# Order loads of a gather issued without a wait between them, and the second layer's scalings divided between two engines

## The chip, the cores and the metric

The kernel runs on one core of a Trainium2 chip. The metric is the device time of one execution in microseconds; the median of three runs is given. The profile is of one execution of its own.

## The reference

A perceiver-like block on `x` (16 batches x 32 channels x 512 points, float32) with three parts. Cut to what matters here:

```python
def _get_graph_features(feats, inds_list, perm, W_lin, b_lin, k=10):     # B=16, N=512, C=32
    for inds in inds_list:                     # four orders of the points (two Morton, two Hilbert keys)
        neigh = gather(feats, inds)            # a window of 10 neighbours in that order
        gf = concatenate([broadcast(center), neigh - center])
    ...                                        # four heads of 32: softmax(q q^T / sqrt(32)) q over the window
    return out @ W_lin.T + b_lin

g1 = _get_graph_features(f0, inds_list, perm1, W_lin1, b_lin1)
feats1 = _lrelu(_instance_norm(einsum(W_conv1, g1))).max(axis=-1)
g2 = _get_graph_features(feats1, inds_list, perm2, W_lin2, b_lin2)
feats2 = _lrelu(_instance_norm(einsum(W_conv2, g2))).max(axis=-1)
x = x + _lrelu(_instance_norm(W_conv3 @ concatenate([feats, feats1, feats2])))
```

Then follow an attention over the batches at each point, and a gated feed-forward with int weights (512 to 1792). `_instance_norm` subtracts the mean over the points and divides by the root of the variance; `_lrelu(v)` is `max(v, 0.2 v)`.

## The kernel before

The program is a row of blocks with a full stop between them: sorting, gather of layer 0, window attention of layer 0, `close_layer`, gather of layer 1, window attention of layer 1, `finish_on_chip` (norm of layer 2, mix, attention over batches), `feed_forward`. Every block gives each engine a program of its own, in a fixed order, tied together by semaphores.

**The gather** (`gather_windows`, run once for each layer) puts the features of 16 batches into the four orders by products with one-hot matrices. A batch `b` needs its order from `orders_scratch`, a transfer of 512 KB (each of 128 partitions gets the same four rows of 512 float16): batches 0 and 1 have theirs on the chip (`first_orders`), batches 2 to 15 get theirs by SyncE's (SP's) `load_orders` (L587) into four buffers, `ordered`. Load `b` from 6 on waits until VectorE has made the masks of batch `b - 4`. VectorE makes four masks a batch (`make_hot`, L693, 128x2048 each); it may be two batches ahead of TensorE (`products_ready`). Between the masks VectorE finds the largest weight after batch 2 (L704 to L707), spreads it after batch 4 (L711), ends batches 0 and 1 after batch 5 (L890 to L896) and scales the weights after batch 6 (L715 to L726). TensorE runs 48 products a batch (L751) and, after the batch, one more that puts the batch before in order (`to_heads_of`, L759, fed by ScalarE's copy L787); ScalarE copies its result out (L782). SP also loads four tiles of centres (`load_centre`, L846, 128 KB each) after order load 4; GpSimd needs them only after the masks of batch 6. Before the change SP waits, after it has issued load 2, until that load has landed.

**The norm of layer 2** (in `finish_on_chip`) scales `hmax` for 8 pairs of batches, two halves each: ScalarE computes `hmax * rstd + away_scaled` (L1641), 128x256 a piece, where `away_scaled` is `-shift * rstd`. VectorE bends each pair after it (`bend`, L1706, 128x512), TensorE takes two pairs at a time into the mix (L1574), and VectorE then takes statistics of the mixed values (L1715 to L1718).

Of the kernel before, what the change touches and what calls it, by code (L numbers as in the profile page):

```python
# [18 lines left out]
ALU = mybir.AluOpType  # L19
# [8 lines left out]
RT = B * C // P  # L28
# [9 lines left out]
PAIRS, STRIP = B // 2, N // 2  # L38
# [545 lines left out]
def load_orders(engine, g, tile, b, loaded):  # L584

    orders = g["orders"]
    engine.dma_start(tile, bass.AP(orders.tensor, orders.offset + b * N, [[0, P], [B * N, METHODS], [1, N]])).then_inc(loaded, 16)  # L587
# [7 lines left out]
def gather_windows(nc, g, layer, sorted_rows):  # L595
# [7 lines left out]
    with ExitStack() as ctx:  # L603
# [5 lines left out]
        def sem(name):  # L609
            handles.append(ctx.enter_context(nc.semaphore(f"{name}_{layer}")))  # L610
            return handles[-1]
# [24 lines left out]
        order_in = [sem(f"order_in{i}") for i in range(ORDERS)]  # L636
# [5 lines left out]
        early = 2  # L642
# [4 lines left out]
        @block.sync  # L647
        def _(sp):
            for b in range(early, B):
                if b - ORDERS >= early:  # L650
                    sp.wait_ge(hot_ready, 4 * (b - ORDERS + 1))
                load_orders(sp, g, ordered[:, b % ORDERS], b, order_in[b % ORDERS])
                if b == early:
                    sp.wait_ge(order_in[b], 16)
                if b == ORDERS:
                    for h in range(HEADS):
                        load_centre(sp, g, layer, centre, 0, h, centre_in)
            for n in range(HSLOTS):
                sp.wait_ge(vectors_made, n + 1)
                for h in range(HEADS):  # L660
                    head = slice(32 * h, 32 * h + 32)
                    sp.dma_start(by_head[head, n, h, :], vectors[head, n, :]).then_inc(heads_in, 16)
            sp.wait_ge(heads_in, 16 * HEADS * HSLOTS)
# [177 lines left out]
def load_centre(engine, g, layer, tile, pair, h, loaded):  # L841

    feats = g["feats"]
    src = bass.AP(feats.tensor, feats.offset + (layer * C + 8 * h) * (B * N) + 2 * pair * N,
                  [[0, METHODS], [B * N, 8], [1, 2 * N]])
    engine.dma_start(tile[32 * h:32 * h + 32, 0:2 * N], src).then_inc(loaded, 16)  # L846
# [622 lines left out]
def finish_on_chip(nc, g, hmax, hstats, strip_stats, sorted_rows):  # L1469
# [4 lines left out]
    layer, GO, GH, QL = 1, 2, 2, N // 4  # L1474
    STEPS, SPAN = 4, QL // 4
    ITS, GROUPS, PAIR = SPAN // 8, 4, 2
    FOUR, ON_VECTOR = RT, 9
    with ExitStack() as ctx:
        def sb(name, shape):
            return ctx.enter_context(nc.sbuf_tensor(name, shape, F32))  # L1480
# [3 lines left out]
        def sem(name):  # L1484
            handles.append(ctx.enter_context(nc.semaphore(name)))
            return handles[-1]

        w_undo, b_scaled = g["w_undo"][layer], g["b_scaled"][layer]
        mean, shift = sb("mean", [P, PAIRS, GH]), sb("shift", [P, PAIRS, GH])
        away, var = sb("away", [P, PAIRS, GH]), sb("var", [P, PAIRS, GH])  # L1490
        rstd, work = sb("norm_rstd", [P, PAIRS, GH]), sb("norm_work", [P, 3, PAIRS, GH])
# [25 lines left out]
        normed_ready, relu_ready = sem("last_normed"), sem("last_relu")  # L1517
        products_ready, fused_ready = sem("mix_products_ready"), sem("mix_fused")
        q_aggregated, q_mean_done, q_spread, q_var_done = (
            sem("q_aggregated"), sem("q_mean_done"), sem("q_spread"), sem("q_var_done"))  # L1520
        queries_ready, base_ready = sem("queries_ready"), sem("base_ready")
        shift_ready, q_ready, x_bent, x_added = sem("shift_ready"), sem("q_ready"), sem("x_bent"), sem("x_added")
        mask_ready, first_stage_ready = sem("mask_ready"), sem("first_stage_ready")
        stage_ready, scored, scores_read = sem("stage_ready"), sem("scored"), sem("scores_read")
# [14 lines left out]
        @block.gpsimd  # L1539
        def _(pool):  # L1540
            nc.gpsimd.tensor_copy(one_hot[:], g["ident"][:])
            nc.gpsimd.tensor_copy(mask[:], g["apart"][:]).then_inc(mask_ready, 1)
            pool.wait_ge(g["x_in"], 64)
            for t in range(FOUR):
                pool.wait_ge(x_bent, t + 1)
                nc.gpsimd.tensor_tensor(of_four(x1, t), of_four(x_rows, t), of_four(x1, t), ALU.add).then_inc(x_added, 1)
            pool.wait_ge(queries_ready, 2)
            for t in range(FOUR):
                nc.gpsimd.tensor_tensor(of_four(base, t), of_four(x1, t), of_four(queries, t), ALU.add).then_inc(base_ready, 1)
# [80 lines left out]
        @block.scalar  # L1630
        def _(act):
            sc = nc.scalar
            act.wait_ge(w_turned, 1)
            sc.activation(w_first[:], misc[:, 0:C], ACT.Copy)
            sc.activation(w_last[:], misc[:, C:2 * C], ACT.Copy)
            sc.activation(average[:], misc[:, P:2 * P], ACT.Copy).then_inc(w_ready, 1)
            newton.on_scalar(act, eps_ready, 1, 1)
            act.wait_ge(shift_ready, 1)
            for pair in range(PAIRS):
                for gh in range(GH):  # L1640
                    ins = sc.activation(hmax[:, pair, gh], hmax[:, pair, gh], ACT.Identity,  # L1641
                                        bias=away_scaled[:, pair, gh:gh + 1], scale=rstd[:, pair, gh:gh + 1])
                ins.then_inc(normed_ready, 1)
            q_newton.on_scalar(act, eps_ready, 2, 2)
            mixed = products[:].rearrange("p t (b l) -> p (t b) l", b=4)
            act.wait_ge(q_ready, 1)
            for t in range(FOUR):
                for b in range(4 * t, 4 * t + 4):
                    ins = sc.activation(x1[:, b, :], mixed[:, b, :], ACT.Identity, bias=q_away[:, 0, b:b + 1],
                                        scale=q_rstd[:, b:b + 1])  # L1650
                ins.then_inc(fused_ready, 1)
            q_newton.on_scalar(act, eps_ready, 3, 3)
            act.wait_ge(q_ready, 2)
            for b in range(ON_VECTOR, B):
                ins = sc.activation(queries[:, b, :], x1[:, b, :], ACT.Identity, bias=q_away[:, 1, b:b + 1],
                                    scale=q_rstd[:, b:b + 1])
            ins.then_inc(queries_ready, 1)

            def make_stage(i):
                if i >= 2:  # L1660
                    act.wait_ge(scored, i - 1)
                whole = queries[:]
                sc.activation(stage[:, i % 2], bass.AP(whole.tensor, whole.offset + i * SPAN,
                                                       [whole.ap[0], [1, SPAN], [QL, B]]), ACT.Copy).then_inc(stage_ready, 1)

            def copy_values(i):
                act.wait_ge(turned_ready, i + 1)
                if i >= 2:
                    act.wait_ge(weighed, i - 1)
                sc.activation(values[:, i % 2], turned[:], ACT.Copy).then_inc(values_ready, 1)  # L1670

            act.wait_ge(queries_ready, 2)
            make_stage(1)
            copy_values(0)
            for i in range(STEPS):
                act.wait_ge(scores_read, i + 1)
                sc.activation(attn[:], logits[:], ACT.Exp, scale=1.0 / SQRT_HD).then_inc(exp_ready, 1)
                if i + 1 < STEPS:
                    copy_values(i + 1)
                if i + 2 < STEPS:  # L1680
                    make_stage(i + 2)

        @block.vector
        def _(dve):
            vec = nc.vector
            chain = Step(dve, step)
            link = chain.then_wait
            for gh in range(GH):
                ins = vec.bn_aggr(strip_stats[:, PAIRS - 1, gh, :], hstats[:, PAIRS - 1, gh].rearrange("p u s -> p (u s)"))
# [12 lines left out]

            def bend(pair):

                dve.wait_ge(normed_ready, pair + 1)
                vec.scalar_tensor_tensor(hmax[:, pair], hmax[:, pair], 0.2, hmax[:, pair], ALU.mult, ALU.max)\  # L1706
                    .then_inc(relu_ready, 1)

            for pair in range(PAIRS):
                bend(pair)  # L1710

            def take_stats(tile, t):

                for b in range(4 * t, 4 * t + 4):
                    ins = vec.bn_stats(parts[:, b, :], tile[:, b, :])  # L1715
                link(ins)
                for b in range(4 * t, 4 * t + 4):
                    ins = vec.bn_aggr(quarter_stats[:, b, :], parts[:, b, :])  # L1718
                return ins
# [14 lines left out]
            for t in range(FOUR):  # L1734
                dve.wait_ge(products_ready, t + 1)
                ins = take_stats(mixed, t)
# [8 lines left out]
            for t in range(FOUR):  # L1745
# [3 lines left out]
                ins = take_stats(x1, t)  # L1749
            join_quarters(1, ins)  # L1750
            for b in range(ON_VECTOR):
                ins = vec.tensor_scalar(queries[:, b, :], x1[:, b, :], q_mean[:, b:b + 1], q_rstd[:, b:b + 1],
                                        ALU.subtract, ALU.mult)
# [356 lines left out]
```

## Time and profile before

| | |
|---|---|
| time, median of 3 runs | 1417.81 us (1417.56 to 1418.24) |
| the profiled execution | 1418.98 us, of which span 1417.2 us |
| TensorE busy | 1135.6 us (80%) |
| VectorE busy | 1021.1 us (72%) |
| ScalarE busy | 741.2 us (52%) |
| GpSimd busy | 761.5 us (54%) |
| first gather | 155.3 to 229.0 us |
| second gather | 615.2 to 690.5 us |
| scalings of the second layer's norm | 1206.5 to 1214.5 us |

The span is the time between the first and the last instruction in the profile; the rest of an execution's time lies around it. Busy shares are means over stages that are limited by different engines, so the table says little of what a change in one stage is worth: that is read in the stage, from who waits for whom. TensorE's clock is granted by the chip and is seen at two levels, 0.50 and 1.00 of full speed.

### The profile page before, as it was taken

What the parts mean: (1) busy time and instruction counts of PE and PEld (TensorE: products, weight loads), DVE (VectorE), ACT (ScalarE), POOL (GpSimd) and SP (SyncE); (2) the same over time, 40 slices, a digit from 0 to 9 for tenths busy, and PEclk for the clock granted to TensorE, in tenths of its full rate; (3) what the DMA queues carried; (4) which work ended last, traced back from release to release, by engine and by line L of the source; (5) the groups of instructions that cost most, each with busy time, mean ns of one, the idle gap of its engine ahead of it and who ended that gap; (6) DMA issues with size and microseconds to landing.
All of it is one profiled execution on the core that took longest, in us unless ns stands there. A gap on an engine that the chain in (4) does not pass through costs nothing. (4 is left out here: it accounts for less than half of the span.)

```text
span 1417.2 us, 112362 instructions
## 1 busy us (share of the span) xinstructions
PE 1135.6 (80%) x51042; PEld 817.0 (58%) x51042; DVE 1021.1 (72%) x2587; ACT 741.2 (52%) x1468; POOL 761.5 (54%) x625
## 2 busy tenths in 40 slices
PE   3510597999999999769789999999999996244998
PEld 2400234676666766523478888888888884042443
DVE  7999686999999999868546666666666663745341
ACT  4810134666666666423457777777777773423330
POOL 4120034999999999511357777777777761110120
PEclk9855699999999999979889999999999997655999
DMA  7510472223223232166345555655556555002001
GB/s 210 169 30 4 70 148 55 72 74 76 70 73 74 72 75 61 42 127 137 90 112 149 142 148 141 149 142 149 145 143 148 139 140 110 0 4 60 1 0 30
DMA packets 94788, 133.98 MB, mean 95 GB/s; under 512 B 19708, under 2 KB 87896, under 8 KB 94680
## 3 DMA queue, kind: packets, MB, share of 16 engines
q1 hardware_dynamic: 83208, 106.03, 31.6%
q10 hardware_dynamic: 8944, 15.69, 5.1%
q0 software_dynamic: 2528, 11.01, 2.4%
q8 instruction: 45, 0.74, 0.2%
q14 instruction: 63, 0.52, 0.1%
HBM read 41.62 MB, written 4.26 MB: 32 GB/s over the span
## 5 line engine op out<-in xcount | busy, mean ns | idle before, releaser
L1043 POOL TENSOR_TENSOR probs<-exps,point_inv 128x480 f32<-128x480 f32 x352 | 357.9, 1037 | 153.6 <-DVE point_inv L1295 140.9
L980 POOL TENSOR_TENSOR shared<-sorted_rows,centre 128x960 f16<-128x960 f32 x170 | 322.1, 1895 | 14.2 <-DMA centre<-feats_scratch 13.9
L1213 PE MATMUL outs<-probsT,room 128*32 128x30 f32 x16896 | 227.8, 198 | 17.8 <-issue 17.0
L1067 ACT ACTIVATE room<-ps_mapped 128x512 f32<-128x512 f32 x352 | 205.6, 594 | 66.7 <-PE ps_mapped L1181 66.7
L1213 PEld LDWEIGHTS outs<-probsT,room 128*32 128x32 f32 x16896 | 197.3, 110 | 42.9 <-issue 35.5
L1074 ACT ACTIVATE probsT<-ps_probsT 128x512 f32<-128x512 f32 x352 | 189.3, 587 | 56.6 <-PE ps_probsT L1191 55.5
L1191 PE MATMUL ps_probsT<-ident,probs 128*128 128x128 f32 x1408 | 193.1, 281 | 29.3 <-issue 26.6
L1282 DVE TENSOR_REDUCE row_max<-scores 128x32 f32<-128x320 f32 x176 | 84.4, 480 | 161.8 <-PE scores L1159 161.8
L1159 PE MATMUL scores<-by_head,apart_points 128*30 128x40 f16 x16896 | 184.3, 186 | 12.2 <-issue 6.9
L1159 PEld LDWEIGHTS scores<-by_head,apart_points 128*30 128x30 f16 x16896 | 161.1, 92 | 40.1 <-ACT apart_points L1105 18.6
L1191 PEld LDWEIGHTS ps_probsT<-ident,probs 128*128 128x128 f32 x1408 | 154.3, 143 | 42.1 <-issue 31.8
L1091 ACT ACTIVATE exps<-shifted 128x320 f32<-128x320 f32 x176 | 83.0, 471 | 153.9 <-DVE shifted L1284 153.6
L1181 PE MATMUL ps_mapped<-w_near,twice 128*30 128x64 f16 x11264 | 149.5, 196 | 3.4 <-issue 2.6
L1181 PEld LDWEIGHTS ps_mapped<-w_near,twice 128*30 128x30 f16 x11264 | 115.5, 96 | 21.8 <-issue 18.0
L1276 DVE STREAM_TRANSPOSE room<-ps_mapped 128x512 f32<-128x512 f32 x176 | 123.8, 704 | 0.0
L751 PE MATMUL products<-hot,room 128*32 128x512 bf16 x1536 | 98.2, 410 | 21.3 <-DVE hot L693 21.3
L1305 DVE BATCH_NORM_STATS2 hstats<-outs 128x6 f32<-128x240 f32 (+1 forms) x264 | 93.9, 383 | 19.9 <-PE outs L1213 19.9
L693 DVE TENSOR_SCALAR hot<-ordered,point 128x2048 bf16<-128x2048 f16 x112 | 81.4, 797 | 30.3 <-DMA ordered<-orders_scratch 18.3
L1172 PE MATMUL ps_mapped<-apart_points,w_wide 128*128 128x480 f16 x352 | 95.0, 391 | 0.5 <-DVE room L1276 0.5
L1284 DVE TENSOR_TENSOR shifted<-scores,row_max 128x320 f32<-128x320 f32 x176 | 86.5, 491 | 6.0
L751 PEld LDWEIGHTS products<-hot,room 128*32 128x32 bf16 x1536 | 40.8, 102 | 86.2 <-DVE hot L693 37.1
L1306 DVE TENSOR_REDUCE hmax<-outs 128x24 f32<-128x240 f32 (+3 forms) x176 | 87.3, 496 | 0.0
(340 smaller groups left out, 1426.0 us busy)
## 6 DMA issues: line engine op xcount, KB each, us to landing
by_head<-shared SPq DMA_DIRECT2D x704, 60.0 KB, 2.0
twice<-shared SPq DMA_DIRECT2D x258, 120.0 KB
ordered<-orders_scratch SPq DMA_DIRECT2D x28, 512.0 KB, 8.9
twice<-shared ACTq DMA_DIRECT2D x94, 120.0 KB, 2.4
centre<-feats_scratch SPq DMA_DIRECT2D x36, 128.0 KB
sorted_rows<-in_L_ffn_down_wq POOLq DMA_DIRECT2D x4, 896.0 KB, 4.8
centre<-feats_scratch ACTq DMA_DIRECT2D x28, 128.0 KB
sorted_rows<-in_L_ffn_gate_wq POOLq DMA_DIRECT2D x4, 768.0 KB, 5.3
```

Source lines behind the costliest of these rows:

```text
L751: ins = nc.tensor.matmul(products[32 * place:32 * place + 32, b % 2, :], by_point[:, s, c, b, :], hot[:, b % 2, c, perm[place], :], start= ...
L980: ins = eng.tensor_tensor(vectors[:, n % VSLOTS].rearrange("p (s c j) -> p s c j", s=STRIPS, j=WIN), unit_rows(sorted_rows, n), unit_centr ...
L1043: gp.tensor_tensor(probs[:, n % 2, groups, 0:BLK].rearrange("p b (q j) -> p b q j", q=TRI), exps[:, n % 2, groups].unsqueeze(2).broadcast_ ...
L1067: sc.activation(mapped[:, n % 2, k * PER_MAP:(k + 1) * PER_MAP, :], ps_mapped[k % 2][:].rearrange("p (b o) -> p b o", o=O), ACT.Copy).then ...
L1074: sc.activation(probsT[:, n % 2, bank], ps_probsT[bank][:], ACT.Copy).then_inc(probsT_ready, 1)
L1159: ins = mm(out.rearrange("p (h j) -> p h j", h=HEADS), apart[:, at:at + BLK], by_head[:, slot, :, point * WIN:(point + 1) * WIN], start=(q ...
L1172: ins = mm(there.rearrange("p e (q j) -> p e q j", q=TRI), g["w_wide"][:, part, :], points, start=(part == 0), stop=(part == 1), skip_grou ...
L1181: ins = mm(ps_mapped[k % 2][32 * h:32 * h + BLK, i * O:(i + 1) * O], twice[:, slot, h // 2, points], w_near[:, h, :], start=True, stop=Tru ...
L1191: ins = nc.tensor.transpose(ps_probsT[bank][:, i, :], probs[:, slot, group * HEADS:(group + 1) * HEADS, :] .rearrange("p h c -> p (h c)"), ...
L1213: ins = mm(outs[slot][go * O + oh * C:go * O + (oh + 1) * C, gh * DATA + e * BLK:gh * DATA + (e + 1) * BLK], mapped[:, slot, strip * SUBS ...
L1276: vec.transpose(mapped[:, n % 2, k * PER_MAP:(k + 1) * PER_MAP, :].rearrange("p b o -> p (b o)"), ps_mapped[k][:]).then_inc(mapped_ready, 1)
L1305: vec.bn_stats(hstats[:, pair, gh, u, :], outs[n % 2][:, gh * DATA:gh * DATA + points * WIN])
```

## The change

It has two parts.

In the gathers of both layers SP no longer waits for order load 2 before it issues load 3.

In the norm of layer 2 VectorE scales the first two pairs itself (`OWN_PAIRS = 2`), with `(hmax - shift) * rstd` in one instruction a half, four in all, ahead of its first bend; ScalarE scales the other six, 12 instructions in place of 16. The bends of pairs 0 and 1 wait for a new semaphore, `own_normed`, the others for ScalarE's count, less two.

```diff
@@ gather_windows, SP
                 load_orders(sp, g, ordered[:, b % ORDERS], b, order_in[b % ORDERS])
-                if b == early:
-                    sp.wait_ge(order_in[b], 16)
                 if b == ORDERS:
                     for h in range(HEADS):
                         load_centre(sp, g, layer, centre, 0, h, centre_in)
@@ finish_on_chip
-    FOUR, ON_VECTOR = RT, 9
+    FOUR, ON_VECTOR, OWN_PAIRS = RT, 9, 2
+        own_normed = sem("own_normed")
@@ ScalarE
-            for pair in range(PAIRS):
+            for pair in range(OWN_PAIRS, PAIRS):
                 for gh in range(GH):
                     ins = sc.activation(hmax[:, pair, gh], hmax[:, pair, gh], ACT.Identity,
                                         bias=away_scaled[:, pair, gh:gh + 1], scale=rstd[:, pair, gh:gh + 1])
@@ VectorE
-                dve.wait_ge(normed_ready, pair + 1)
+                if pair < OWN_PAIRS:
+                    dve.wait_ge(own_normed, pair + 1)
+                else:
+                    dve.wait_ge(normed_ready, pair - OWN_PAIRS + 1)
                 vec.scalar_tensor_tensor(hmax[:, pair], hmax[:, pair], 0.2, hmax[:, pair], ALU.mult, ALU.max)\
                     .then_inc(relu_ready, 1)
 
+            for pair in range(OWN_PAIRS):
+                for gh in range(GH):
+                    ins = vec.tensor_scalar(hmax[:, pair, gh], hmax[:, pair, gh], shift[:, pair, gh:gh + 1],
+                                            rstd[:, pair, gh:gh + 1], ALU.subtract, ALU.mult)
+                ins.then_inc(own_normed, 1)
             for pair in range(PAIRS):
                 bend(pair)
```

## Rows read from the trace of the kernel before

**Rows 1.** Waits of the first gather: us in total, times, longest.
```profile
DVE hot L693 <- DMA ordered<-orders_scratch: 8.5, 2, 5.9
```
**Rows 2.** Waits of the second gather, same columns.
```profile
DVE hot L693 <- DMA ordered<-orders_scratch: 9.8, 3, 4.9
```
**Rows 3.** Timeline of the first gather: start, us, engine, what, count, idle before.
```profile
155.33 10.00 SPq L587 DMA_DIRECT2D ordered<-orders_scratch  x3
...
165.38 5.64 SPq L846 DMA_DIRECT2D centre<-feats_scratch  x4
...
166.78 0.25 DVE L707 TENSOR_REDUCE w_top<-w_scaled 128x1 f32<-128x96 f32 x1
...
168.08 1.02 PE L759 MATMUL permuted<-gathered,to_heads 128*128 128x512 f32 x2
...
172.91 5.39 DVE L693 TENSOR_SCALAR hot<-ordered,point 128x2048 bf16<-128x2048 f16 x8 [5.87 <-DMA ordered<-orders_scratch]
173.72 5.19 PE L751 MATMUL products<-hot,room 128*32 128x512 bf16 x48 [4.61 <-DVE hot L693]
...
179.89 2.77 PE L751 MATMUL products<-hot,room 128*32 128x512 bf16 x48
...
182.73 2.74 DVE L693 TENSOR_SCALAR hot<-ordered,point 128x2048 bf16<-128x2048 f16 x4 [4.24 <-PE products L751]
...
183.96 2.77 PE L751 MATMUL products<-hot,room 128*32 128x512 bf16 x48
...
192.87 2.82 PE L751 MATMUL products<-hot,room 128*32 128x512 bf16 x48 [1.33 <-DVE hot L693]
```
**Rows 4.** Timeline of the second gather, same columns.
```profile
615.15 8.64 SPq L587 DMA_DIRECT2D ordered<-orders_scratch  x3
...
632.38 4.46 PE L751 MATMUL products<-hot,room 128*32 128x512 bf16 x48 [4.48 <-DVE hot L693]
...
642.19 2.74 DVE L693 TENSOR_SCALAR hot<-ordered,point 128x2048 bf16<-128x2048 f16 x4 [4.51 <-DMA ordered<-orders_scratch]
...
652.72 4.46 PE L751 MATMUL products<-hot,room 128*32 128x512 bf16 x48 [2.08 <-DVE hot L693]
```
**Rows 5.** Order loads by time of issue: issue ns, first and last start, landing us.
```profile
L587 SPq DMA_DIRECT2D shared<-orders_scratch x2: 381/439/497, 596.0 to 596.4; - x2
...
DMA to landing us min/median/max: 7.8/9.6/11.3
...
L587 SPq DMA_DIRECT2D ordered<-orders_scratch x2: 372/924/1477, 163.4 to 163.9; - x2
...
DMA to landing us min/median/max: 9.4/10.5/11.6
...
L587 SPq DMA_DIRECT2D ordered<-orders_scratch x2: 592/612/633, 171.1 to 171.7; - x2
...
DMA to landing us min/median/max: 11.6/11.9/12.3
...
L587 SPq DMA_DIRECT2D ordered<-orders_scratch x2: 534/658/783, 629.1 to 629.9; - x2
...
DMA to landing us min/median/max: 13.0/13.3/13.6
```
**Rows 6.** Windows: busy us PE, PEld, DVE, ACT, POOL; clock, DMA share, GB/s.
```profile
168.00:169.00 1.00, 1.00 (x7) 0.28 (x3) 0.00 (x0) 0.60 (x1) 0.00 (x0) 1.00 0.81 75
...
173.00:174.00 1.00, 0.28 (x4) 0.14 (x8) 1.00 (x2) 0.00 (x0) 0.00 (x0) 0.50 0.95 219
...
603.00:604.00 1.00, 0.00 (x0) 0.00 (x0) 0.96 (x4) 0.00 (x0) 0.00 (x0) 0.50 0.80 261
```
**Rows 7.** Timeline of the scalings, and of layer 0's (603.05), columns as rows 3.
```profile
603.05 0.73 DVE L1444 TENSOR_SCALAR hmax<-hmax,shift,norm_rstd 128x256 f32<-128x256 f32 x2
...
1206.52 7.97 ACT L1641 ACTIVATE hmax<-hmax,away_scaled,norm_rstd 128x256 f32<-128x256 f32 x16 [1.64 <-DVE away_scaled L1701]
...
1214.52 0.69 DVE L1706 SCALAR_TENSOR_TENSOR hmax<-hmax 128x512 f32<-128x512 f32 x1 [0.29 <-ACT hmax L1641]
```

## The prediction

> **What bounds the kernel now.** I read the granted clock and the forty slices of the page first: they show two long window-attention stages, and before each a short stage in which everything waits for everything in turn, the gather of windows. The chain of waits that ended last reaches back only to 1284 us, so it does not cover the edits; the kernel is a row of stages with a full stop between them, and a microsecond taken from a stage is a microsecond at the end if that stage's last finisher moves. So I went to the waits of the two gathers and to the timeline there. In the first, VectorE stood 8.5 us for loads of orders [rows 1], in the second 9.8 us [rows 2]. The profile puts VectorE's 4.24 us before batch 5 (182.73) down to TensorE [rows 3], but load 5 was issued at 171.1 and landed 11.6 us later, at 182.7 [rows 5]: a third load wait, larger than half of what the waits view counts.
>
> TensorE sets the end of a gather. Once fed, it takes 2.77 us for a batch and about 1.02 for the product that puts the one before in order: 3.79 us a batch (4.07 from batch 4 to 5, 179.89 to 183.96, with one more small product) [rows 3]. Call the start of batch n on TensorE Bn. The reader is to see three breaks in that beat. B3 could have been 168.08 + 1.02 = 169.10 and was 173.72, because order load 3, issued at 163.4, landed 9.4 us later, at 172.8 [rows 5]; batch 3 then took 5.19 us and not 2.77, at a granted clock of 0.50 after the idle stretch [rows 3, 6]. B5 was 183.96. B7 was 192.87, and it hangs on VectorE: batch 5's masks start at 182.73, and ending batches 0 and 1, batch 6's masks and the scaling of the weights follow in order, so B7 is 10.14 us after VectorE starts batch 5 [rows 3]. In the second gather B3 could have been 632.38 - 4.48 = 627.90, VectorE starts batch 5 at 642.19, and B7 is 652.72, 10.53 us later [rows 4]. After B7 both gathers run on TensorE's beat to their end, so the gain of a gather is by how much B7 comes earlier.
>
> **Edit 1, the order loads.** Removed: SP's wait for load 2. It issued that load at 155.33 and the next at 163.4; now loads 2, 3 and 4 go out in a row (about 0.4 us each), then the four loads of centres, then load 5, which waits for nothing. No instruction is added. SP's later loads (6 on) still wait for masks. What does the first load suffer with two behind it? The trace has the case: the two loads at 596.0 have nothing between them; the first landed in 7.8 us and the second in 11.3, thus 3.9 after the first [rows 5]. The load alone took 8.1 (163.4, when SP went on, less 155.33), so I cost the delay of load 2 at nothing; the bound from above is load 3 with load 4 behind it, 9.4, that is 1.3 us more. Cover: VectorE's masks of batch 2 would start at 164.7, TensorE gets each a moment after it would have wanted it, and its maximum of the weights (L707, which ended at 167.03) would end by 168.3, before TensorE is through with batch 2. Without that cover it costs 1.3 us.
>
> The rate tells why. While one load is at the head of the queue 75 GB/s move, though load 4 and centres are queued behind; once it is through, 219 and even 261 [rows 6]. So queued loads come 2.7 us (load 4 after 3: 163.9 + 11.6 less 163.4 + 9.4) to 3.9 us (the pair) after each other [rows 5], and not 8. New landings: load 2 at 163.4, load 3 at 166.1 to 167.3, load 4 at 168.8 to 171.2. VectorE wants load 3 at 167.0 (after L707) and load 4 at 169.8 (four masks take 2.74); TensorE needs the masks of batch 4 only by 172. So B3 = 169.10, B4 = 172.89 and B5 = 176.96 if load 5 is there: 7.0 us earlier each.
>
> The Trainium skill (DMA: Bandwidth & Descriptors, Anatomy of one DMA) gives about 2 us plus the bytes at 436 GB/s for a DMA issued from GpSimd; for 512 KB that estimate is 3.2 us, where the row has 8.1. By the page no load would ever be late and the sum would be the best case below; the row decides, so load 5 is what I have to price.
>
> Load 5 is the next thing to be late. SP took 1.48 us for load 4's issue, where load 2 took about 0.4, and 5.64 for the four centres behind a busy queue [rows 3, 5], so load 5 went out 7.2 us after load 4's issue began (163.9 to 171.1). In the second gather it went out at 629.1, 5.3 after the end of load 4's issue (615.15 + 8.64) [rows 4, 5]; with half a microsecond for that issue, 5.8. I take the same stretches behind the new starts 156.2 and 616.0: load 5 goes out at 163.4 and 621.8, and lands 11.6 and 13.0 us later [rows 5], at 175.0 and 634.8. Then B7 is the later of TensorE's beat (B5 + 2 x 3.79) and VectorE's chain:
> First gather: max(184.54, 175.0 + 10.14) = 185.1, before 192.87: 7.7 us.
> Second gather: B5 = 627.90 + 3.79 + 4.07 = 635.76; max(643.34, 634.8 + 10.53) = 645.3, before 652.72: 7.4 us. There batch 7 took 4.46 us after 2.08 us of idle [rows 4]; at the full clock it is 2.77. The new idle time is 645.3 - 643.3 = 2.0, at the edge, so I count half of the 1.69: 0.8. Sum 8.2 us.
>
> Bounds. From below (most gain): load 5 lands by 174.4 and 632.8. The bytes allow it: loads 3, 4 and 5 and the centres are 2.1 MB, 9.6 us at 219 GB/s after 163.4, thus 173.0. Gain 8.3 and 9.4 + 1.7 = 11.1. From above: SP is held longer, since two big loads, not one, stand in the queue. One more load at 2.7 us puts load 5 at 177.7 and 637.5: gains 192.87 - 187.8 = 5.0 and 652.72 - 648.0 = 4.7.
>
> **Edit 2, the scalings.** ScalarE's 16 scalings take 7.97 us, 0.50 each [rows 7]; each bend follows its pair, the last begins at 1214.52. Four of them go to VectorE: ScalarE is done 4 x 0.498 = 2.0 us earlier. VectorE does 128x256 scalings in 0.73 for two in layer 0 [rows 7], the same operation, so 1.5 us for four, from the same moment, 1206.5, in which it idled until ScalarE had done a pair. Then bends: 1208.0 + 7 x 0.69 = 1212.8 starts the last at the latest, while ScalarE lets it begin at 1214.52 - 1.99 = 1212.5. Both near one another, so the gain is 1.7 to 2.0; I take 2.0. New wait: a bend waits for VectorE's own scalings, with nothing else behind it that isn't behind them already. GpSimd is idle. TensorE's last group then ends before VectorE reaches it, so nothing eats this, and the statistics after it are a chain on VectorE.
>
> **Sum.** 7.7 + 8.2 + 2.0 = 17.9 us. Span 1417.2 to 1399.3; the profiled execution took 1418.98 and would take 1401.1; the median of the runs, 1417.81, is 1.2 below that one, so 1399.9. A change under 0.2% (2.8 us) can't be told from none.
>
> **The rivals.**
> Load 5 late (SP clogged): the upper bound above, 5.0 + 4.7 + 2.0 = 11.7, 1406.1 us. For it: SP's issues do stretch behind a busy queue, 1.4 us for one load of centres against 0.4 for a load of orders at rest. In the extreme, load 5 goes out only when load 4 has nearly landed (169.5), lands at 181.1, and a gather gains 1.6: 1412.6. Against it: the centres are small, and 11.6 us to landing already holds a backlog of load 4 and the centres.
> No late load at all: best case, 8.3 + 11.1 + 2.0 = 21.4, 1396.4 us. For it: the bytes. Against: landing took 11.6 and 13.0.
> Slower: the loads share the engines evenly and load 2, the first needed, comes last. Were 2.1 MB (loads 2 to 4 and the centres) to move together at 75 GB/s, 28 us, it would land near 185 (the start-up is small beside it); B7 would be near 185 + 0.8 + 4 x 3.79 + 4.07 = 205, 12 us later than now, in both gathers: 1417.8 + 24 - 2 = 1440. It decides once load 2 lands later than about 173 (the same sum from 173 gives 193). Against it: the first of the pair landed in 7.8 us and the 219 to 261 GB/s behind it [rows 5, 6].
> The Trainium skill (DMA: Bandwidth & Descriptors, Queues, rings and completion order) has descriptors of one ring consumed in ring order, which speaks for load 2 first and against this rival; the same page says (Issuing engines are not separate DMA queues) that DMAs of all issuers interleave on the same 16 engines, which would be the rival. By that rule the time is the 1440. The pair of loads agrees with the first.
>
> **How the numbers follow.** My forecast (own range 1398 to 1403) 0.55; no late load, 1395 to 1398, 0.15; load 5 late, 1403 to 1409, 0.22, beyond that but faster 0.03; within 0.2% 0.03; slower 0.02. Faster 0.95, same 0.03, slower 0.02. Range 1396.0 to 1408.0.
>
> **What would show it.** After: SP's three order loads within 1.5 us at the start of both gathers; load 2 in about 8 us, loads 3 and 4 each about 3 us behind; no 4.6 us gap before batch 3, and batch 3 in 2.77 us at clock 1.0; gathers shorter by 7 to 9 us; 12 scalings on ScalarE in 6.0 us and four on VectorE; last bend at 6.0 us after the first scaling, not 8.0. It is wrong if load 2 takes over 10 us, or if load 5 leaves SP later than 10 us after load 2, or if a later load becomes the one that VectorE waits for.

## The result, and the profile after

| | before | after |
|---|---|---|
| time, median | 1418.03 us (1417.56 to 1418.45, 4 runs) | 1405.09 us (1404.70 to 1407.24, 4 runs) |
| the profiled execution | 1418.98, span 1417.2 | 1405.22, span 1403.4 |

The ratio is 0.9912 (0.9895 to 0.9929): the kernel is 12.9 us faster. Predicted was 17.9, 1399.9 us, with a range of 1396.0 to 1408.0. The measured time lies in the range and outside the forecast's own 1398 to 1403, near the rival "load 5 late", which was worked out at 1406.1 and had a chance of 0.22.

The profiled spans can be cut at the same instructions in both kernels. The first gather went from 73.7 to 68.9 us, the second from 75.4 to 68.0, the stretch from ScalarE's first scaling to the first statistics of the mixed values from 8.6 to 6.7. These are 4.8, 7.4 and 2.0, together 14.2, where the span is shorter by 13.7; the other stages differ by 0 to 1.3 us in either sign (the first products of the feed-forward took 74.2 before and 75.5 after, and 73.5 to 74.5 in the eight kernels below, on the same code). Predicted were 7.7, 8.2 and 2.0. Lines after the removed wait have moved up by two: L693 is L691 now, L751 is L749, L846 is L844.

The timeline of the first gather after, for [rows 3]: start, us, engine, what, count, idle before and what ended it.

```profile
155.00 1.60 SPq L587 DMA_DIRECT2D ordered<-orders_scratch  x3
...
156.65 7.62 SPq L844 DMA_DIRECT2D centre<-feats_scratch  x4
...
163.48 2.74 DVE L691 TENSOR_SCALAR hot<-ordered,point 128x2048 bf16<-128x2048 f16 x4 [2.95 <-DMA ordered<-orders_scratch]
...
168.82 2.74 DVE L691 TENSOR_SCALAR hot<-ordered,point 128x2048 bf16<-128x2048 f16 x4 [1.83 <-DMA ordered<-orders_scratch]
...
169.63 2.82 PE L749 MATMUL products<-hot,room 128*32 128x512 bf16 x48 [1.46 <-DVE hot L691]
...
173.47 2.74 DVE L691 TENSOR_SCALAR hot<-ordered,point 128x2048 bf16<-128x2048 f16 x4 [1.90 <-DMA ordered<-orders_scratch]
...
174.27 2.82 PE L749 MATMUL products<-hot,room 128*32 128x512 bf16 x48 [0.77 <-DVE hot L691]
...
177.61 2.74 DVE L691 TENSOR_SCALAR hot<-ordered,point 128x2048 bf16<-128x2048 f16 x4 [1.22 <-DMA ordered<-orders_scratch]
...
187.74 2.82 PE L749 MATMUL products<-hot,room 128*32 128x512 bf16 x48 [1.69 <-DVE hot L691]
```

The three order loads leave in 1.6 us, and of the 4.6 us gap before batch 3 1.5 us are left. VectorE now waits for a load four times, at batches 2, 3, 4 and 5, 7.9 us in all; before the change it was three times, at batches 2, 3 and 5, 12.8 us with the 4.24 us that the profile puts down to TensorE. Each wait is now for a load that arrives a little behind need. TensorE's last break is again before batch 7, at 187.74.

The timeline of the second gather after, for [rows 4].

```profile
610.72 1.70 SPq L587 DMA_DIRECT2D ordered<-orders_scratch  x3
...
612.47 6.22 SPq L844 DMA_DIRECT2D centre<-feats_scratch  x4
...
618.73 34.06 SPq L587 DMA_DIRECT2D ordered<-orders_scratch  x10
...
624.34 2.77 PE L749 MATMUL products<-hot,room 128*32 128x512 bf16 x48
...
632.00 2.74 DVE L691 TENSOR_SCALAR hot<-ordered,point 128x2048 bf16<-128x2048 f16 x4 [2.79 <-DMA ordered<-orders_scratch]
...
642.52 2.82 PE L749 MATMUL products<-hot,room 128*32 128x512 bf16 x48 [2.08 <-DVE hot L691]
```

Here batch 3 runs on the beat; load 5 is the late one, and the wait before batch 7 is 2.08 us as before the change, but the batch after it takes 2.82 us and not 4.46.

Four order loads of the first gather after, by time of issue, for [rows 5]: loads 2 and 3, then loads 3 and 4, then load 5. Columns as there.

```profile
L587 SPq DMA_DIRECT2D ordered<-orders_scratch x2: 379/440/501, 155.0 to 155.4; - x2
...
DMA to landing us min/median/max: 8.4/10.8/13.3
...
L587 SPq DMA_DIRECT2D ordered<-orders_scratch x2: 501/562/622, 155.4 to 156.0; - x2
...
DMA to landing us min/median/max: 13.3/15.3/17.4
...
L587 SPq DMA_DIRECT2D ordered<-orders_scratch x1: 639/639/639, 164.3 to 164.3; - x1
...
DMA to landing us min/median/max: 13.2/13.2/13.2
```

Load 2 took 8.4 us, load 3 13.3, load 4 17.4: they land at 163.4, 168.7 and 173.4, in the order of issue and 4.7 to 5.3 us apart. Load 5 lands at 177.5. The windows of the same stretch, for [rows 6]: the last number is GB/s, ahead of it the DMA share and the clock.

```profile
160.00:161.00 1.00, 1.00 (x27) 0.54 (x20) 0.53 (x1) 0.50 (x1) 0.00 (x0) 1.00 1.02 62
161.00:162.00 1.00, 1.00 (x25) 0.49 (x21) 0.00 (x0) 0.10 (x1) 0.00 (x0) 1.00 1.02 80
162.00:163.00 1.00, 1.00 (x21) 0.37 (x13) 0.00 (x0) 0.00 (x0) 0.00 (x0) 1.00 0.96 205
...
167.00:168.00 1.00, 1.00 (x7) 0.30 (x3) 0.00 (x0) 0.60 (x1) 0.00 (x0) 1.00 0.99 220
```

With three order loads and centres queued the rate is still 61 to 88 GB/s until the first load is nearly through, and 123 to 240 GB/s after it, 184 on the mean of 163.4 to 173.4 us. The DMA share is near 1.0 at 62 GB/s as at 220, so it does not tell how much is moved. The granted clock stays at 1.00 (2.4 GHz).

The timeline of the scalings after, for [rows 7].

```profile
1193.46 1.38 DVE L1713 TENSOR_SCALAR hmax<-hmax,shift,norm_rstd 128x256 f32<-128x256 f32 x4
...
1193.58 6.02 ACT L1640 ACTIVATE hmax<-hmax,away_scaled,norm_rstd 128x256 f32<-128x256 f32 x12 [1.63 <-DVE away_scaled L1700]
...
1194.75 3.69 DVE L1708 SCALAR_TENSOR_TENSOR hmax<-hmax 128x512 f32<-128x512 f32 x6
...
1199.63 0.69 DVE L1708 SCALAR_TENSOR_TENSOR hmax<-hmax 128x512 f32<-128x512 f32 x1 [0.30 <-ACT hmax L1640]
```

The last bend starts 6.05 us after ScalarE's first scaling, where it was 8.00.

Of what the prediction said one would see, these did not come: the first gather is 4.8 us shorter and not 7 to 9, and in it loads 3 and 4 land 4.7 to 5.3 us apart and not about 3. Its signs of being wrong did not come either: load 2 took 8.4 and 7.6 us (limit 10), load 5 left SP 9.3 and 8.0 us after load 2 (limit 10), and no load after load 5 was waited for.

### The profile page after: what moved, and what is told of

It reads as the page before. It is cut to its first block and busy times, and to the rows that moved or that the text cites. A ratio compares the mean times of both kernels' runs of the same rounds, so it can differ in the third digit from the quotient of the medians.

```text
span 1403.4 us, 112362 instructions
## 1 busy us (share of the span) xinstructions
PE 1135.6 (81%) x51042; PEld 818.7 (58%) x51042; DVE 1021.2 (73%) x2591; ACT 740.1 (53%) x1464; POOL 766.5 (55%) x625
## 5 line engine op out<-in xcount | busy, mean ns | idle before, releaser
L1189 PE MATMUL ps_probsT<-ident,probs 128*128 128x128 f32 x1408 | 193.3, 281 | 29.2 <-issue 26.8
L1157 PE MATMUL scores<-by_head,apart_points 128*30 128x40 f16 x16896 | 183.6, 186 | 12.8 <-issue 8.0
L1157 PEld LDWEIGHTS scores<-by_head,apart_points 128*30 128x30 f16 x16896 | 161.3, 92 | 39.6 <-ACT apart_points L1103 17.9
L1179 PEld LDWEIGHTS ps_mapped<-w_near,twice 128*30 128x30 f16 x11264 | 115.6, 96 | 20.9 <-issue 17.2
L749 PE MATMUL products<-hot,room 128*32 128x512 bf16 x1536 | 92.8, 393 | 14.5 <-DVE hot L691 14.5
L691 DVE TENSOR_SCALAR hot<-ordered,point 128x2048 bf16<-128x2048 f16 x112 | 81.1, 794 | 18.4 <-DMA ordered<-orders_scratch 14.2
L1287 DVE TENSOR_REDUCE row_sum<-exps 128x32 f32<-128x320 f32 x176 | 83.2, 473 | 3.3 <-ACT exps L1089 3.3
```

Of the source, the lines that this page charges most:

```text
L749: ins = nc.tensor.matmul(products[32 * place:32 * place + 32, b % 2, :], by_point[:, s, c, b, :], hot[:, b % 2, c, perm[place], :], start= ...
L1157: ins = mm(out.rearrange("p (h j) -> p h j", h=HEADS), apart[:, at:at + BLK], by_head[:, slot, :, point * WIN:(point + 1) * WIN], start=(q ...
L1179: ins = mm(ps_mapped[k % 2][32 * h:32 * h + BLK, i * O:(i + 1) * O], twice[:, slot, h // 2, points], w_near[:, h, :], start=True, stop=Tru ...
L1189: ins = nc.tensor.transpose(ps_probsT[bank][:, i, :], probs[:, slot, group * HEADS:(group + 1) * HEADS, :] .rearrange("p h c -> p (h c)"), ...
```

## The experiments

Of the predicted gain 5 us were missing, 3.7 of them in the gathers. The theory: the loads that now queue up (three of orders, four of centres, 2 MB in all) keep load 5 back, and the centres, which nobody needs yet, are what can be taken out. The rivals: that the cost lies elsewhere (VectorE's chain before batch 7, or the tail), and that the removed wait never mattered as much as the centres. Two kernels undo one part of the change each, two move the centres, one spreads the centres and one uses a second queue, and two touch the remaining steps. Edits are against the changed kernel. The first four ran on one chip (the kernel before: 1418.00 us, 17 runs), the other four on another (1416.35 us, 9 runs).

**Each part alone.** `e1_orders_only` takes the wait away and leaves the scalings as they were.

```diff
-            for pair in range(OWN_PAIRS, PAIRS):
+            for pair in range(PAIRS):
...                                      # the bends wait for normed_ready, pair + 1, again
-            for pair in range(OWN_PAIRS):
-                for gh in range(GH):
-                    ins = vec.tensor_scalar(hmax[:, pair, gh], ...)
-                ins.then_inc(own_normed, 1)
```

> Only the wait after order load 2 is taken away; the scalings stay on ScalarE. The stages' lengths say that the two gathers gave 12.2 us (73.8 to 68.9 and 75.3 to 68.0) and the scalings 2.0. If the parts add up, this kernel is 10.5 to 12 us faster than the one before (ratio 0.992), and the stage from the first scaling to the first statistics is 8.6 us again. If the gathers' gain were eaten later (feed-forward longer by 1.3 us, as in the changed kernel), the same loss of 1.3 us should stand here too; if that loss is chance, the feed-forward's first product stage is 74.2 us or anything between 74 and 76.

Measured: 1406.39 us (1403.69 to 1409.18, 6 runs), ratio 0.9921 (0.9907 to 0.9935). Its gathers took 69.2 and 68.6 us and its scalings 8.6. Its first product stage of the feed-forward took 74.5 us, so the 75.5 of the change's profile is not what the edit costs.

`e2_scalings_only` puts the wait back.

```diff
                 load_orders(sp, g, ordered[:, b % ORDERS], b, order_in[b % ORDERS])
+                if b == early:
+                    sp.wait_ge(order_in[b], 16)
```

> Only the scalings are divided; the wait after load 2 is back. My account: 2.0 us less from the first scaling to the first statistics (6.6 for 8.6 us), both gathers as before (73.8 and 75.3), 2 us faster in all, ratio 0.9986. Rival: the statistics after it wait for TensorE's last group, or the stage after it is longer, and the whole is within 0.5 us of before.

Measured: 1414.46 us (1412.41 to 1416.70, 11 runs), ratio 0.9980 (0.9971 to 0.9988). Scalings 6.7 us, gathers 75.4 and 74.8. So edit 1 is worth 11.6 us (1418.00 less 1406.39) and edit 2 3.5 by medians (1418.00 less 1414.46) and 2.0 by the stage; together 15.1, against 12.9 measured for both. The intervals reach 1.2 to 2.4 us either way, so this does not show that the parts interfere. One profile of a gather is not exact either. The code of before ran the gathers in 73.7 and 75.4 us in its own profile and in 75.4 and 74.8 here. The changed gathers took 68.9 and 68.0 in theirs, 69.2 and 68.6 in `e1`, 69.9 and 70.3 in `e7` below, which has them too: the same code repeats to within 2.3 us a gather.

**The centres.** `e3_centres_late` issues the four loads of centres after order load 8 and not after load 4.

```diff
-                if b == ORDERS:
+                if b == 8:
                     for h in range(HEADS):
                         load_centre(sp, g, layer, centre, 0, h, centre_in)
```

> The changed kernel with the four loads of centres issued after order load 8 and not after load 4. Theory A, the centres are in the way: SP spends 7.6 us on their issue before load 5, and their 0.5 MB moves among loads 3 and 4, which landed 13.3 and 17.4 us after issue. Then load 3 lands 11 us and load 4 14 us after issue, load 5 leaves SP within 3 us of load 2 and is never waited for, and the gathers are 2 to 3 us shorter each (66 and 66): 4 to 6 us faster than the changed kernel. Theory B, the loads of orders themselves come no faster than one in some 4.5 us behind the first: loads 3 and 4 land as in the changed kernel, 13 and 17 us, and the gathers stay at 68 to 69 us.

Measured: 1400.22 us (1399.39 to 1401.11, 4 runs), ratio 0.9876 (0.9862 to 0.9891), against 0.9912 (0.9895 to 0.9929) of the change. Gathers 67.4 and 66.8 us. Its timeline, first gather:

```profile
168.19 2.74 DVE L691 TENSOR_SCALAR hot<-ordered,point 128x2048 bf16<-128x2048 f16 x4 [0.87 <-DMA ordered<-orders_scratch]
...
174.22 2.74 DVE L691 TENSOR_SCALAR hot<-ordered,point 128x2048 bf16<-128x2048 f16 x4
174.50 6.07 SPq L844 DMA_DIRECT2D centre<-feats_scratch  x4
...
184.39 2.77 PE L749 MATMUL products<-hot,room 128*32 128x512 bf16 x48
...
191.19 10.57 DVE L691 TENSOR_SCALAR hot<-ordered,point 128x2048 bf16<-128x2048 f16 x10 [3.31 <-DMA ordered<-orders_scratch]
```

The gather starts at 155.52, so batch 7 (184.39) starts 28.9 us after it, on TensorE's beat, where the change has 32.7 and the best case of the prediction 29.2. Load 5, issued behind loads 2 to 4 alone, landed at 174.1; in the changed kernel 177.5. In the three profiles that have the changed gathers (the change, `e1`, `e7`) load 5 landed 22.5 to 23.5 us after the start of the first gather and 21.2 to 21.9 after that of the second; in `e3` 18.6 and 18.5. It landed 4.1 to 7.0 us after load 4 there and 2.9 and 1.4 us after it here. The gap is wider than the spread: the centres kept load 5 back. Loads 3 and 4 are another matter: they took 12.1 and 14.7 us, then 11.2 and 16.1, where theory A had 11 and 14; in `e1`, with the centres, it was 12.2 and 14.8, then 11.5 and 13.9. So the centres are not what makes these two late. Whether load 5 is kept back by SP's time or by the bytes of the centres no run separates.

The last line shows what the move costs: the centres now stand in front of loads 9 and 10, which took 10.5 and 11.3 us to land. Load 9 could have left SP when the masks of batch 5 were made, at 177.0, and left at 180.6; VectorE waits 3.31 us for it before batch 9 (the expectation of `e9` below calls it load and batch 10). The transfer was moved, not hidden.

`e4_wait_centres_late` is the same with the removed wait put back: the rival under which the centres alone are the matter.

```diff
+                if b == early:
+                    sp.wait_ge(order_in[b], 16)
-                if b == ORDERS:
+                if b == 8:
```

> The wait after load 2 is back, but the centres come after load 8; scalings divided. By theory A both the wait and the centres cost, and either alone helps: load 3 (issued at about 163.4) lands after 8 us and not 9.4, load 5 leaves SP at once and lands by 177.5; the gathers are 70 and 69 us, about 5 us each under those of before. If the wait is all that cost (theory B), the gathers are within 2 us of before, 72 to 74 us.

Measured: 1406.66 us (1405.14 to 1408.65, 5 runs), ratio 0.9924 (0.9912 to 0.9937). Gathers 71.6 and 70.0 us. Its timeline:

```profile
172.37 2.74 DVE L693 TENSOR_SCALAR hot<-ordered,point 128x2048 bf16<-128x2048 f16 x4 [4.71 <-DMA ordered<-orders_scratch]
173.18 4.46 PE L751 MATMUL products<-hot,room 128*32 128x512 bf16 x48 [4.33 <-DVE hot L693]
```

In the first gather the gap before batch 3 and its slow batch are back. Load 3 took 8.2 and 7.8 us, as theory A has it, but in the first gather load 5 landed at 180.9, 15.8 us after its issue, and not by 177.5. With the centres out of the way the wait costs 4.2 and 3.2 us of stage (71.6 less 67.4, 70.0 less 66.8), 6.4 us of time. Both were in the way: moving the centres alone takes 7.5 us off the two gathers (149.1 to 141.6), removing the wait alone 12.2 (136.9), both 14.9 (134.2). Each of these sums is from one profile.

`e9_centres_spread` issues one load of centres behind each of order loads 8 to 11.

```diff
-                if b == ORDERS:
-                    for h in range(HEADS):
-                        load_centre(sp, g, layer, centre, 0, h, centre_in)
+                if 8 <= b < 8 + HEADS:
+                    load_centre(sp, g, layer, centre, 0, b - 8, centre_in)
```

> The changed kernel with the loads of centres issued one at a time, one after each of the order loads 8, 9, 10 and 11. With all four after load 8 the start of the gather was on TensorE's beat, but load 10 left SP 6 us late and VectorE waited 3.3 us for it at batch 10 (191.19). If SP's time on the four centres was what made it late, no wait for orders after load 4 is over 1 us, and both gathers are 65.0 to 66.5 us, 1 to 3 us in all below 1400.2. If the bytes of the centres were it, the wait comes back spread over batches 9 to 12 and the gathers stay at 67.

Measured: 1396.48 us (1395.48 to 1397.27, 4 runs), ratio 0.9859 (0.9844 to 0.9874), the fastest version here, 19.9 us under the kernel before on its chip. Gathers 65.1 and 67.0 us. In its timeline of the first gather the wait of 3.31 us is gone (this kernel's masks are L690):

```profile
174.94 0.74 SPq L843 DMA_DIRECT2D centre<-feats_scratch  x1
...
184.34 2.77 PE L748 MATMUL products<-hot,room 128*32 128x512 bf16 x48
...
188.10 2.77 PE L748 MATMUL products<-hot,room 128*32 128x512 bf16 x48
...
191.49 2.74 DVE L690 TENSOR_SCALAR hot<-ordered,point 128x2048 bf16<-128x2048 f16 x4 [0.57 <-DMA ordered<-orders_scratch]
191.86 2.77 PE L748 MATMUL products<-hot,room 128*32 128x512 bf16 x48
```

The second gather still waits, 6.9 us in four times by its waits, 3.9 of them for load 4, which took 17.2 us to land; it was to take 65.0 to 66.5 us. Against e3 the medians are 3.7 us apart but on different chips, and the ratios' intervals overlap; the first gather is 2.3 us shorter (65.1 against 67.4), which is also the spread of a gather, and the second is not. That the wait for load 9 is gone is shown; that spreading beats moving in one lump in time is likely, not shown. GpSimd, which reads the centres, now starts at 196.9 in place of 188.9 us, and the gather's end does not wait for it.

**Two queues.** `e10_load3_on_scalar` is e9 with load 3 issued by ScalarE at the start of the gather, in its own queue beside SP's.

```diff
             for b in range(early, B):
+                if b == 3:
+                    continue
@@ ScalarE, ahead of its first copy
+            load_orders(act, g, ordered[:, 3 % ORDERS], 3, order_in[3 % ORDERS])
```

> As the run with the centres spread, but order load 3 is issued by ScalarE, on its own DMA queue, at the start of the gather. It asks what holds the first load at 75 to 88 GB/s. Theory C, each load is put out at that pace and queues work side by side: loads 2 and 3 both land in about 8 to 9 us, some 150 GB/s move in the first 6 us, load 4 (now second on SP's queue) lands in 11 to 12, and VectorE never waits for loads 3 and 4. Theory D, the limit is the same few rows or the engines: loads 2 and 3 share the 80 GB/s, load 2 lands at 12 us or later, and the gathers are 3 us longer or more.

Measured: 1397.19 us (1395.18 to 1398.88, 4 runs), ratio 0.9867 (0.9852 to 0.9882). The windows of e9, then of e10, at the same distance from the start of the gather:

```profile
160.00:161.00 1.00, 1.00 (x24) 0.56 (x20) 1.00 (x2) 0.00 (x0) 0.00 (x0) 1.00 1.27 86
161.00:162.00 1.00, 1.00 (x28) 0.49 (x23) 0.26 (x1) 0.60 (x1) 0.00 (x0) 1.00 0.77 48
```

```profile
160.00:161.00 1.00, 1.00 (x16) 0.50 (x12) 1.00 (x2) 0.00 (x0) 0.00 (x0) 0.50 1.11 144
161.00:162.00 1.00, 1.00 (x16) 0.42 (x12) 0.14 (x1) 0.00 (x0) 0.00 (x0) 0.50 0.95 148
162.00:163.00 1.00, 1.00 (x20) 0.47 (x16) 0.00 (x0) 0.60 (x1) 0.00 (x0) 0.78 1.01 195
```

Two queues moved 144 and 148 GB/s where one moved 86 and 48 (over 157 to 163 us the means are 133 and 75), load 2 still landed in 8.7 us, and load 3 landed at 165.4, 9.8 us after the start, where e9 has 12.2. So the slow pace of the first 8 us is not the limit of the sixteen engines together; theory D is out. Load 4 landed after 13.1 and 12.2 us, not 11 to 12. Of loads 2 to 5 VectorE waited for load 2 alone. It was no faster: e9's first gather was on the beat up to batch 7 already, and gathers of 65.5 and 66.0 us (131.5 together) stand against 65.1 and 67.0 (132.1). The Trainium skill (DMA: Bandwidth & Descriptors, Issuing engines are not separate DMA queues) says that issuing from several engines saves only the sequencer's time. Here load 3 landed 2.4 us earlier than in e9, where SP spent 0.50 us on its issue, so at the start of the gather the second queue gave more than that; the total time agrees with the page.

**The step before batch 7.** `e5_weights_after_7` moves VectorE's scaling of the weights one batch later.

```diff
-                if b == 6:
+                if b == 7:
                     scale_weights()
```

> The changed kernel with the scaling of the weights put after the masks of batch 7, not batch 6; nothing else. My account says that batch 7 on TensorE hangs on VectorE's chain of batch 5's masks, the end of batches 0 and 1, batch 6's masks and the scaling (3.4 us); TensorE waited 1.69 us there in the first gather and 2.08 in the second. Then both waits go, and each gather is 1.5 to 2.1 us shorter: 67.2 and 66.0, 3 to 4 us in all. Rival: the wait moves to batch 8, whose masks then come 3.4 us later with TensorE less far behind; the gathers gain under 0.5 us.

Measured: 1403.06 us (1400.66 to 1407.07, 5 runs), ratio 0.9905 (0.9891 to 0.9918), which does not differ from the change's. Its second gather:

```profile
636.07 2.82 PE L749 MATMUL products<-hot,room 128*32 128x512 bf16 x48 [2.15 <-DVE hot L691]
...
643.63 2.89 PE L749 MATMUL products<-hot,room 128*32 128x512 bf16 x48
...
649.11 2.82 PE L749 MATMUL products<-hot,room 128*32 128x512 bf16 x48 [1.53 <-DVE hot L691]
```

The wait before batch 7 (643.63) is gone and one of 1.53 us stands before batch 8, as the rival has it; in the first gather there is neither. In this profile load 5 landed later than in the change's (VectorE waited 4.45 and 3.41 us for it, not 1.22 and 2.79), and the profiled execution is the slowest of the five, so its gathers, 70.6 and 69.6 us, say nothing on the total. The 3 to 4 us that were forecast did not come by the medians either (0.9905 against 0.9912). It stays open what this edit is worth once the loads are in time.

**Three pairs.** `e7_three_pairs` gives VectorE three pairs.

```diff
-    FOUR, ON_VECTOR, OWN_PAIRS = RT, 9, 2
+    FOUR, ON_VECTOR, OWN_PAIRS = RT, 9, 3
```

> The changed kernel with three pairs scaled on VectorE and five on ScalarE. With two, VectorE was without a gap for its first six bends and waited 0.2 and 0.3 us for ScalarE at the last two, so the two engines are nearly level. If VectorE is then the bound, it scales until 2.0 us and bends eight times at 0.6: the last bend begins 6.2 us after the start, against 6.05 with two pairs, and the stage is 6.6 to 6.9 us. If ScalarE is still the bound, the stage is 5.7 us.

Measured: 1407.64 us, one run; the stage from scalings to statistics took 6.6 us, with two pairs 6.7.

```profile
1196.88 2.02 DVE L1713 TENSOR_SCALAR hmax<-hmax,shift,norm_rstd 128x256 f32<-128x256 f32 x6
1196.99 5.03 ACT L1640 ACTIVATE hmax<-hmax,away_scaled,norm_rstd 128x256 f32<-128x256 f32 x10 [1.64 <-DVE away_scaled L1700]
1198.81 4.90 DVE L1708 SCALAR_TENSOR_TENSOR hmax<-hmax 128x512 f32<-128x512 f32 x8
```

ScalarE is done 1 us earlier, and VectorE's eight bends now run without a wait: the bound has passed to VectorE. The third pair gains nothing.

## Why the prediction came out as it did

**What bounds a gather.** Right. The stage ends move with B7, and B7 with load 5: the start of batch 7 came 32.74 us after the start of the first gather where it was 37.54, and 31.80 where it was 37.57.

**VectorE's chain.** Right: 187.74 less 177.61 is 10.13 (10.14 used), 642.52 less 632.00 is 10.52 (10.53). It is the same row of instructions, without a wait in it, so it repeats.

**Load 2 not delayed by what stands behind it.** Right: 8.4 and 7.6 us (8.1 used). The rival in which the loads share the engines evenly is out: loads landed in the order of issue in every gather after. As the rates show, the load at the head went at 61 to 93 GB/s by the microsecond with 1.5 MB behind it, and at 71 to 88 in the first gather before the change with nothing behind it. The sentence on interleaving that the prediction set against this, from the Trainium skill (DMA: Bandwidth & Descriptors, Issuing engines are not separate DMA queues), is about DMAs that different engines start; these loads were all SP's, so it gave the rival no support.

**New landings.** This step failed. Loads 3 and 4 were to land at 166.1 to 167.3 and 168.8 to 171.2, 2.7 to 3.9 us apart; they came at 168.7 and 173.4, 5.3 and 4.7 apart. The spacing was taken from two pairs of loads; no row of before had three in a row, and the 219 GB/s behind it was one microsecond's, where the mean measured was 184. In the second gather they came at 622.8 and 626.2, 4.4 and 3.4 apart. The same code in `e1` has 4.5 and 3.2 in the first gather, and e3, without the centres, 4.4 and 3.1: the first spacing is 4.2 us or more in each gather of the change, `e1` and `e7`, which is over the 3.9 allowed, and the second varies from 3.0 to 5.0 from one profile to the next. Why is open. This made B3 and B4 late, but not B7, for load 5 came later still.

**Load 5.** Mis-sized, and it is the term that decided. From the start of the gather VectorE began batch 5 at 22.61 us (177.61 less 155.00) and not at 19.67 (175.0 less 155.33): 2.9 us late. Of these, 1.2 are SP's: four centres took 7.62 us to issue, where the 5.64 of before was carried over, 2.0 more, while load 4's issue took 0.62 for 1.48, 0.9 less; and 1.6 are the landing, 13.2 us for 11.6. In the second gather it began at 21.28 and not 19.65: 1.6 late, 1.4 of it the issue (618.73 less 610.72 is 8.01, against 6.65), 0.2 the landing. In `e1` and `e7`, with the same gathers, it began at 22.9 and 23.6 us in the first and 21.9 and 22.0 in the second: the term was too small by 1.6 to 3.9 us, and the change's own profile shows it at its best. The upper bound of the prediction held SP longer by one load, 2.7 us, and gave gains of 5.0 and 4.7; B7 gained 4.8 and 5.8. The reason named for that rival, SP held behind a fuller queue, was two fifths of it in the first gather and nearly all in the second; so the rival's reason is right in part. That its time was near the measured one is in part luck: it had 11.7 us, the stages gave 14.2 and the medians 12.9. That the centres were the load to take away, e3 shows.

**The clock.** Counted at half, came in full: batch 7 of the second gather took 2.82 us, not 4.46, though its wait was 2.08 us in both: 1.6 and not 0.8. That was luck: `e7`, with the same gathers and a wait of 2.09 us, ran it in 4.21 us, at half clock.

By terms: 7.7 was 4.8 (2.9 lost at load 5), 8.2 was 7.4 (1.6 lost, 0.8 won back by the clock), 2.0 was 2.0. This makes 14.2 of stage, and the other stages of that one profile gave back 0.4. Of the span's 13.7 the medians show 12.9: the profiled execution of before was 0.95 us above its median, that of after 0.13.

**Edit 2.** Right: twelve scalings in 6.02 us, four in 1.38 (1.5 used), the last bend at 6.05. Only the prices were a shade high (a bend that does not wait takes 0.60 us, 0.69 used); the cover, VectorE idle until ScalarE had done a pair, was there.

## What to carry to other kernels

When a wait between loads is removed, write down everything that now stands in the same queue, with the issue time of each under the new backlog, not under the old: here the late load was the one behind a transfer that nobody needed yet. That transfer could be cut up and slipped between later loads, which took the ratio from 0.9912 to 0.9859, over half as much again as the change. Before a difference of a stage between two profiles is read, look at how far the same code differs from itself: here 2.3 us a gather. Ask of each early load when its first reader starts, and order the queue by that.

## What the runs showed of the hardware

- Order loads of 512 KB that SP issued right behind one another at the start of a gather took it 0.38 us for the first, 0.50 for the second, 0.62 to 0.73 for the third (in one gather, `e5`'s first, it was 1.42 and 0.50), and 2.67 to 3.10 for the fourth, which only e3 and e9 have. In e10 SP's third took 1.71 and 1.86 us, with another load on ScalarE's queue. The number of loads not yet landed does not decide alone: load 7 of the change, issued at 171.6 us, took 0.36 with three of them. The load that took 3.10 us to issue landed 16.9 us after the issue began.
- A load at the head of SP's queue took 7.6 to 8.7 us in every kernel, while the loads behind it, up to load 5, landed 1.4 to 6.6 us apart (the change, e3 and e9). The Trainium skill (DMA: Bandwidth & Descriptors, Anatomy of one DMA) has 2 us plus the bytes at 436 GB/s for DMAs that GpSimd issues, an estimate of 3.2 us for 512 KB; no order load here, all issued by SP or ScalarE, comes near it. In e10 ScalarE's queue moved 1,056 packets and 1.05 MB more than in e9, for its two order loads: some 1 KB a packet. Whether the size of the packets sets the slow start was not tried.
- The length of TensorE's wait does not tell at which clock the next batch runs. Second gathers, a batch at half clock (4.21 or 4.46 us) or at full clock (2.82), with the wait before it in brackets; `e7`, `e2` twice, `e4`:

```profile
644.40 4.21 PE L749 MATMUL products<-hot,room 128*32 128x512 bf16 x48 [2.09 <-DVE hot L691]
...
634.14 4.46 PE L751 MATMUL products<-hot,room 128*32 128x512 bf16 x48 [2.71 <-DVE hot L693]
...
646.25 2.82 PE L751 MATMUL products<-hot,room 128*32 128x512 bf16 x48 [2.53 <-DVE hot L693]
...
629.24 2.82 PE L751 MATMUL products<-hot,room 128*32 128x512 bf16 x48 [3.56 <-DVE hot L693]
```

  The granted clock falls from 1.00 to 0.50 within 1 to 2 us of the start of the first two and stays at 1.00 in the others. A batch at half clock shortly before is not what decides either: `e2` had one at 634.14 and ran at full clock after waits of 2.53 and 2.09 us, and `e7`, at full clock from 620 us on, fell to half clock all the same. What decides was not tried.
